# A graph network on one core: the last gather of a group covers 96 partitions, and SyncE fetches the other 32 rows

### Which function is being tuned?

```python
# layer 0: message of an edge, summed at its destination
message = concatenate([x[src], x[dst], edge_feat], axis=1)
message = gamma * normalise(relu(message @ W_msg + b_msg)) + beta
agg     = segment_sum(message, dst)           # + node_feat
x       = layernorm(x + agg + node_feat)
# layer 1
e = relu(concatenate([x[src], x[dst]], -1) @ Wm1 + bm1) @ Wm2 + bm2
m = segment_sum(e * edge_attr_96, dst)
x = layernorm(x + relu(concatenate([x, m], -1) @ Wu1 + bu1) @ Wu2 + bu2)
```

### Which lines change?

From group 28 of the first layer and group 2 of the second, up to the one before the last, the last gather of a group (slot 4, tile 4) covers partitions 0 to 95. SyncE loads the 32 indices of partitions 96 to 127 into a row of SBUF, reads them into registers, eight ahead of each batch, and issues 32 transfers of one row each, eight in each of the first four steps of the group. The reader of slot 4 waits for them as well: the store in the first layer, TensorE in the second. A few semaphores of VectorE's are merged, without other effect on the order.

```diff
+    SIDE, SIDE_STEPS = 32, 4
+    OWN, SIDE_LOAD = P - SIDE, SIDE // SIDE_STEPS
+    SIDE_FROM = (FILL + NCH, 2)
...
+            def load_side_indices(i):
+                sp.sem_inc(turn, 1)
+                with nc.allow_non_contiguous_dma(reason="32 single indices of a group"):
+                    sp.dma_start(side_idx[:, :], src_v[bass.ds(i, 1), OWN:, TG - 1:TG].rearrange("a p t -> a (p t)")).then_inc(side_idx_in, 16)
+
+            def load_side_rows(k, i, j):
+
+                if j == 0:
+                    before = (G - 1 - SIDE_FROM[0]) * k - SIDE_FROM[k]
+                    sp.wait_ge(side_idx_in, 16 * (before + k + 1) + 16 * i)
+                    sp.sem_inc(turn, 1)
+                p = SIDE_LOAD * j
+                named = f"side{k}_{i}_" if isinstance(i, int) else f"side{k}_"
+                regs = [sp.alloc_register(f"{named}{p + m}") for m in range(SIDE_LOAD)]
+                sp.load(regs, side_idx[0:1, p:p + SIDE_LOAD])
+                for m in range(SIDE_LOAD):
+                    row = sp.snap(regs[m], donate=True, min_val=0, max_val=N - 1)
+                    sp.dma_start(grows[OWN + p + m:OWN + p + m + 1, STEPS - 1, (ST - 1) * C:], srows[k][bass.ds(row, 1), :])\
+                      .then_inc(side_in[k], 16)
+                if j == SIDE_STEPS - 1:
+                    load_side_indices(i + 1)
...
-            def queue_group(i):
+            def queue_group(i, side=False):
                 for j in range(STEPS):
+                    if side and j == STEPS - 1:
+                        sp.wait_ge(side_in[0], 16 * SIDE * (1 - SIDE_FROM[0]) + 16 * SIDE * i)
+                        sp.sem_inc(turn, 1)
                     enqueue(i, j, True)
+                    if side and j < SIDE_STEPS:
+                        load_side_rows(0, i, j)
...
-            def refill(i, first, end, store, more):
+            def refill(i, first, end, store, more, side=True):
...
+                    if side and j < SIDE_STEPS:
+                        load_side_rows(1, i - 1, j)
...
-                with pool.Fori(EARLY * (1 - k), G) as i:
+                def gather_group(i, side=False):
...
+                            rows_ = OWN if side and j == STEPS - 1 and t == ST - 1 else P
                             pool.indirect_dma_start(
-                                out=grows[:, j, t * C:(t + 1) * C], out_offset=None, in_=srows[k],
-                                in_offset=bass.IndirectOffsetOnAxis(ap=idx[:, j, t:t + 1], axis=0)).then_inc(gathered[j], 16)
+                                out=grows[0:rows_, j, t * C:(t + 1) * C], out_offset=None, in_=srows[k],
+                                in_offset=bass.IndirectOffsetOnAxis(ap=idx[0:rows_, j, t:t + 1], axis=0)).then_inc(gathered[j], 16)
+
+                with pool.Fori(EARLY * (1 - k), SIDE_FROM[k]) as i:
+                    gather_group(i)
+                with pool.Fori(SIDE_FROM[k], G - 1) as i:
+                    gather_group(i, True)
+                gather_group(G - 1)
...
                 pe.wait_ge(gathered[j], 16 * ST * (G - EARLY + 1) + 16 * ST * i)
+                if j == STEPS - 1 and not (isinstance(i, int) and (i < SIDE_FROM[1] or i == G - 1)):
+                    pe.wait_ge(side_in[1], 16 * SIDE * (1 - SIDE_FROM[1]) + 16 * SIDE * i)
```

More of the change, by code:

```diff
@@ L165, in build_gnn @@
         grows = sb("grows", [P, STEPS, STC])
+        side_idx = sb("side_idx", [1, SIDE], I32)
         onehot = sb("onehot", [P, STEPS, ST * P])
@@ L216, in build_gnn @@
         ce_ready, ce_done, wc1_ready = sem("ce_ready"), sem("ce_done"), sem("wc1_ready")
-        ea_in, ea_hi, ea_rest, ea_mid, ea_split, eaT_done, eaT_sb = (sem(n) for n in (
-            "ea_in", "ea_hi", "ea_rest", "ea_mid", "ea_split", "eaT_done", "eaT_sb"))
+        ea_in, ea_part, ea_split, eaT_done, eaT_sb = (sem(n) for n in ("ea_in", "ea_part", "ea_split", "eaT_done", "eaT_sb"))
         a_he, a_relu, a_bn, turn, a_mv = (sem(n) for n in ("a_he", "a_relu", "a_bn", "turn", "a_mv"))
         first_rows = [sem(f"first_rows{g}") for g in range(EARLY)]
-        xn_scaled, xn_added, xn_done = (sem(n) for n in ("xn_scaled", "xn_added", "xn_done"))
+        xn_step, xn_done = sem("xn_step"), sem("xn_done")
         class EdgeSems:
@@ L248, in build_gnn @@
         P_out = sem("P_out")
+        side_idx_in = sem("side_idx_in")
+        side_in = [sem(f"side_in{k}") for k in range(2)]
         general_known = sem("general_known")
@@ L262, in build_gnn @@
         s_in = [sem(f"s_in{m}") for m in range(len(S_PARTS) - 1)]
-        y_scaled, y_added, y_ready = (sem(n) for n in ("y_scaled", "y_added", "y_ready"))
+        y_added, y_ready = sem("y_added"), sem("y_ready")
         h1_out = [sem(f"h1_out{b}") for b in range(2)]
@@ L477, in _ @@
             sp.dma_start(sums[0][N:NR, :], zeros[:, 0:C1]).then_inc(L0.sums_out, 16)
-            with sp.Fori(FILL + NCH, G - 1) as i:
-                queue_group(i)
+            load_side_indices(SIDE_FROM[0])
+            with sp.Fori(SIDE_FROM[0], G - 1) as i:
+                queue_group(i, True)
             for j in range(STEPS):
@@ L583, in refill @@
                         store_end(i - 3)
-            refill(1, True, False, False, True)
-            refill(2, False, True, False, True)
+                    if side and j < SIDE_STEPS:
+                        load_side_rows(1, i - 1, j)
+            refill(1, True, False, False, True, False)
+            refill(2, False, True, False, True, False)
+            load_side_indices(SIDE_FROM[1])
             with sp.Fori(3, G - 1) as i:
@@ L1519, in split_high @@
                 after(dve, eaT_done, m)
-                step(nc.vector.tensor_copy(ea9[:, :, 0, :, :], beside(eas[:, :, :])), ea_hi, m + 1)
-                nc.vector.tensor_tensor(ea_r[:, :, :], eas[:, :, :], ea9[:, :, 0, 0, :], ALU.subtract).then_inc(ea_rest, 1)
+                step(nc.vector.tensor_copy(ea9[:, :, 0, :, :], beside(eas[:, :, :])), ea_part, 3 * m + 1)
+                nc.vector.tensor_tensor(ea_r[:, :, :], eas[:, :, :], ea9[:, :, 0, 0, :], ALU.subtract).then_inc(ea_part, 1)
             def split_rest(m):
-                dve.wait_ge(ea_rest, m + 1)
-                step(nc.vector.tensor_copy(ea9[:, :, 1, :, :], beside(ea_r[:, :, :])), ea_mid, m + 1)
+                dve.wait_ge(ea_part, 3 * m + 2)
+                step(nc.vector.tensor_copy(ea9[:, :, 1, :, :], beside(ea_r[:, :, :])), ea_part, 3 * m + 3)
                 nc.vector.tensor_tensor(ea9[:, :, 2, :, :], beside(ea_r[:, :, :]), ea9[:, :, 1, :, :], ALU.subtract)\
@@ L1593, in add_features @@
                 xt, ht = x_all[0:NP, bass.ds(i * C, C)], h_all[0:NP, bass.ds(i * C, C)]
-                step(nc.vector.tensor_tensor(ht, ht, rows[:, 0, :], ALU.mult), xn_scaled, i + 1)
-                step(nc.vector.tensor_tensor(xt, xt, ht, ALU.add), xn_added, i + 1)
+                step(nc.vector.tensor_tensor(ht, ht, rows[:, 0, :], ALU.mult), xn_step, 2 * i + 1)
+                step(nc.vector.tensor_tensor(xt, xt, ht, ALU.add), xn_step, 2 * i + 2)
                 nc.vector.tensor_tensor(xt, xt, rows[:, 1, :], ALU.add).then_inc(xn_done, 1)
@@ L1806, in norm_stats @@
                     last = nc.vector.bn_stats(ln_bn[b][:, j, :], y_ch[b][:, j * C:(j + 1) * C])
-                step(last, norm_step, 3 * c + 1)
+                step(last, norm_step, 4 * c + 2)
                 dve.sem_inc(turn, 1)
@@ L1810, in norm_stats @@
                     last = nc.vector.bn_aggr(ln_mv[b][:, j, :], ln_bn[b][:, j, :])
-                step(last, norm_step, 3 * c + 2)
+                step(last, norm_step, 4 * c + 3)
                 nc.vector.tensor_scalar(ln_mv[b][:, :, 1], ln_mv[b][:, :, 1], EPS, None, ALU.add).then_inc(norm_eps, 1)
@@ L1816, in norm_scale @@
                 dve.wait_ge(norm_root, c + 1)
-                step(nc.vector.reciprocal(ln_rs[b][:, :], ln_rs[b][:, :]), norm_step, 3 * c + 3)
+                step(nc.vector.reciprocal(ln_rs[b][:, :], ln_rs[b][:, :]), norm_step, 4 * c + 4)
                 nc.vector.scalar_tensor_tensor(ln_nb[b][:, :], ln_mv[b][:, :, 0], -1.0, ln_rs[b][:, :], ALU.mult, ALU.mult)\
@@ L1826, in message_sums @@
                 step(nc.vector.tensor_tensor(y3, s_all[:, c * CH:(c + 1) * CH, 0:C], rows[:, 0, :].unsqueeze(1).to_broadcast([NP, CH, C]), ALU.mult),
-                     y_scaled, c + 1)
+                     norm_step, 4 * c + 1)
                 dve.wait_ge(y_added, 2 * c + 2)
```

### What does the profiler show before the change?

One profiled execution on the slowest core, in us unless ns is written; L12 is line 12 of the kernel. 1 busy time (PEld: TensorE's weight loads), 2 busy tenths in 40 slices (PEclk: granted clock), 3 DMA queues, 4 the chain that ended last, 5 costly groups with the idle time before them and its releaser, 6 DMA issues.

```text
span 8003.1 us, 200076 instructions
## 1 busy us (share of the span) xinstructions
PE 6839.2 (85%) x67998; PEld 6511.8 (81%) x67998; DVE 3750.8 (47%) x8909; ACT 3411.7 (43%) x6092; POOL 5965.2 (75%) x6307
## 2 busy tenths in 40 slices
PE   7777789999999977777678888888888888888888
PEld 7666679999999977777678888888888888888887
DVE  1699977776777744444442232322323232222222
ACT  3577766666666644444332222222222222222222
POOL 7777777777777777777657777777777777777776
PEclk9999999999999988887779999999999999999999
DMA  5433345555555544444333333333333333333332
GB/s 149 128 104 102 97 124 151 151 153 150 152 152 152 151 124 123 124 123 124 117 95 84 84 84 84 85 84 83 85 83 85 84 83 85 84 84 84 84 84 75
DMA packets 802167, 866.86 MB, mean 108 GB/s; under 512 B 425500, under 2 KB 699128, under 8 KB 801878
## 3 DMA queue, kind: packets, MB, share of 16 engines
q0 software_dynamic: 200000, 307.60, 16.1%
q1 hardware_dynamic: 431566, 361.05, 15.5%
q10 hardware_dynamic: 170562, 197.71, 8.9%
HBM read 673.25 MB, written 192.45 MB: 108 GB/s over the span
## 4 chain that ended last, share of the span: by engine, by line
POOL 66%; issue 26%; DMA 6%; PE 1%; POOLq 1%; SPq 0%; DVE 0%; ACT 0%; ACTq 0%; DVEq 0%
POOL grows L675 65%; DMA grows<-source_rows,idx 3%; DMA idx<-in_src 3%; POOL x_all L644 1%; PE ps L713 0%; SPq L455 0%; DMA h_rows<-xs 0%; POOLq L666 0%; PE ps L697 0%; POOLq L673 0%; ACT xT L1070 0%; DMA proj_w<-in_L_gnn_W_msg 0%; DMA h_all<-sums 0%; DMA source_rows<-u_st 0%; SPq L446 0%
## 5 line engine op out<-in xcount | busy, mean ns | idle before, releaser
L675 POOL DMA_INDIRECT grows<-source_rows,idx x6175 | 5843.9, 946 | 1959.4 <-issue 1852.8
L831 PE MATMUL ps<-hm,onehot 128*128 128x97 f32 (+1 forms) x12500 | 1720.5, 287 | 242.1 <-ACT hm L1227 242.0
L831 PEld LDWEIGHTS ps<-hm,onehot 128*128 128x128 f32 x12500 | 1586.1, 202 | 260.2 <-ACT hm L1227 258.6
L984 PE MATMUL ps<-onehotT,win 128*96 128x128 bf16 x9375 | 1128.6, 233 | 538.7 <-DMA grows<-source_rows,idx 532.6
L1653 DVE TENSOR_TENSOR hm<-ps,pre 128x480 f32<-128x480 f32 x625 | 411.2, 658 | 2495.8 <-PE ps L994 2495.8
L1186 ACT COPY onehotT<-ps 128x640 bf16<-128x640 bf16 x1252 | 857.4, 685 | 1407.4 <-PE ps L823 1345.1
L984 PEld LDWEIGHTS ps<-onehotT,win 128*96 128x96 bf16 x9375 | 955.8, 134 | 611.5 <-issue 457.2
L986 PE MATMUL ps<-ident,grows 128*96 128x128 f32 x6250 | 1411.9, 311 | 0.0
L1579 DVE TENSOR_TENSOR onehot<-ps,rel 128x640 f32<-128x640 f32 x1254 | 1030.9, 822 | 211.6 <-PE ps L831 164.8
L1366 ACT ACTIVATE heT<-ps 96x640 f32<-96x640 f32 x625 | 437.0, 699 | 1492.2 <-PE ps L986 1492.2
L1156 ACT ACTIVATE heT<-ps,cols 96x640 f32<-96x640 f32 x1251 | 961.9, 789 | 184.6 <-DVE ea L1526 160.9
(11 more groups left out here) (189 smaller groups left out, 6405.2 us busy)
## 6 DMA issues: line engine op xcount, KB each, us to landing
pre<-gathered_queue ACTq DMA_DIRECT2D x625, 240.0 KB
pre<-in_edge_attr SPq DMA_DIRECT2D x625, 240.0 KB
gathered_queue<-grows SPq DMA_DIRECT2D x610, 240.0 KB
grows<-source_rows,idx POOLq DMA_INDIRECT x6175
idx<-in_src SPq DMA_DIRECT2D x1235, 2.5 KB
eas<-in_edge_attr ACTq DMA_DIRECT2D x251, 50.0 KB
h_all<-h_rows SPq DMA_DIRECT2D x250, 48.0 KB
source_rows<-u_st SPq DMA_DIRECT2D x40, 234.4 KB
```

The source lines that it names most:

```text
L675: pool.indirect_dma_start(out=grows[:, j, t * C:(t + 1) * C], out_offset=None, in_=srows[k], in_offset=bass.IndirectOffsetOnAxis(ap=idx[:, ...
L831: last = nc.tensor.matmul(ps[:, 6, 0:WIDTH[k]], onehot[:, j, t * P:(t + 1) * P], hm[:, j, t, 0:WIDTH[k]], start=False, stop=(j == STEPS - ...
L984: nc.tensor.matmul(o, win[:, m * C:(m + 1) * C], onehotT[:, j, t * P:(t + 1) * P], start=(m == 0), stop=False)
```

### How fast was the old version?

| what | value |
|---|---|
| median of 3 runs | 8004.44 us (8002.86 to 8007.78) |
| profiled execution, its own time | 8004.89 us |
| its span in the trace | 8003.1 us |
| Pool busy | 5965.2 us (75%) |
| TensorE matmuls busy | 6839.2 us (85%) |
| VectorE busy | 3750.8 us (47%) |
| ScalarE busy | 3411.7 us (43%) |
| core's DMA engines busy, 400 to 3000 us / 3350 to 7950 us | 50% / 35% |

### What did the forecast say?

Pool's gather issue was taken to bound both layers; 218 shortened gathers would save 22 to 44 us, likeliest 35 us, with SyncE's added work just fitting at no cost, giving 7970 us, range 7950 to 8060 us.

### Did it help?

The edit cost 12.7% of the run time.

The changed kernel takes 9018.74 us (9010.56 to 9028.03, 4 runs) against 8004.0 us (8002.86 to 8007.78, 4 runs), ratio 1.1266, 95% interval 1.1252 to 1.128. Its profiled execution spans 9026.3 us.

A forecast was written before the change was run, and what follows sets the result against it.

The forecast's parts named there:

- Bursts cost nothing and only a mean over 31 us does: SyncE's queue, second layer: indices load nearly a group ahead, so only mean work above 31 us a group would cost time.
- 29 to 34 us: SyncE's work in a second-layer group after the change, against 14 us before and 31 us available; expected just to fit.
- a few more: SyncE's four register reads a group: a few us on top of 13 to 16 us for 32 one-row transfers.
- 3 us for each window: SyncE, second layer: three window transfers behind a DRAM register read, some 3 us each, beside ten transfers costing 5 us.
- The forecast's worst case: Second layer: SyncE needs about 33 us, 122 groups lose about 2 us each, kernel about 8230 us; chance of slower 0.25.
- 0.10 to 0.20 us: Pool, both layers: saving per gather cut to 96 rows; 22 to 44 us over 218 gathers, 35 us likeliest.
- faster by over 0.2%: Whole kernel: the outcome given a chance of 0.62.
- Pool's issue bounds both layers: Both layers: Pool's gather issue sets the pace, about 31.2 us for a group of 25; the wait chain is 66% Pool.
- The first layer has room for SyncE's rows: SyncE, first layer: ten other transfers take about 5 us, so the added row transfers fit into a group.

### Why was the prediction wrong?

**The outcome.** The forecast was 7970 us, faster; the kernel took 9018.74 us against 8004.0 us. The main cause is a loop of waits between SyncE and TensorE in the second layer, on top of more work than SyncE's queue can do in a group. A group went from 31.4 to 39.7 us. With the same 32 row transfers sent to a spare tile for which TensorE does not wait it took 33.6 us. So 2.2 of the 8.3 us are SyncE's work and 6.1 us, three quarters, are the loop; SyncE's queue waited 6.5 us a group in the changed kernel and for no engine with the rows unread.

**"Bursts cost nothing and only a mean over 31 us does": this step failed, and with it the forecast.** It priced SyncE's new work by its sum in a group alone, not by when it is issued and who waits for it. It holds for the indices, which Pool reads nearly a group later. It was not asked of the rows, which TensorE needs at the end of the same group, while SyncE sends a batch only after its wait for the slot that TensorE has just used. After the last batch SyncE has nothing it may do but wait: a landing of 1.4 us, TensorE's work on slot 4, then VectorE; and TensorE in turn waits until SyncE has gone through four steps. Such a loop costs even a queue with time to spare: with 16 rows a group instead of 32, about 26 us of work, the kernel was still 3.5% slower (ratio 1.0349); with these 16 rows issued one step earlier it was level with the kernel before (1.0002), and with 16 unread rows too (1.0001). With all 32 rows the earlier place left it 9.3% slower (1.0933): SyncE's work is then longer than Pool's period, and part of the loop's waits stayed, 4.2 us a group.

**A second price inside the loop was not seen: TensorE's clock.** In one group of the changed kernel's trace its granted clock was 0.50, the 1.2 GHz level, after 12 us of idle time and through 8.4 us of work on slot 4; the ten matmuls of one product took 2.08 us there and 1.10 us a step later. That is among the worst groups. Over 116 groups the work on slot 4 took 7.1 us on the mean and that on any other slot 4.5 us, so the clock costs about 2.6 us a group. With 16 rows the idle time was half as long and this price the same, 7.3 against 4.5 us. The Trainium skill, "TensorE: Matmul & The Clock Gate", Part 1, says that "the default state is throttled, and activity releases the throttle"; the trace agrees with it, 0.50 behind the wait and 0.95 in the 9.6 us after. How much of the whole loss goes with these 2.6 us was not isolated.

**SyncE's work: "29 to 34 us", expected just to fit.** It measured 33.6 us and does not fit into 31.2. The transfers were priced well: 0.41 us each, 13 us for 32. The reads around them, "a few more", came to 4.3 us: four reads of eight indices at 0.72 us each plus a gap of some 0.2, and the indices' own transfer at 0.6. What is left of the 33.6 us for the old work is about 16 us, where the forecast put 14, although its 3 us for each window already held one of the ten transfers that it counted apart. The total lay inside the stated 29 to 34 us, but its upper part was set aside without a row for it. The forecast's worst case, SyncE's pace at 33 us and a kernel of about 8230 us, is near the kernel with unread rows, 8281.17 us (8021.07 us before on that chip), though the stated range ended at 8060 us, short even of that case. As the bad end for the real change it was 790 us too low, since the loop was not in it. The Trainium skill, "DMA: Bandwidth & Descriptors", section "Latency and other measured facts", gives a floor of about 600 ns for such a read (`tensor_load`). The reads from DRAM agree, 0.63 us for a window's base and 1.32 us for the read ahead of it, and so does the one of eight indices from SBUF, 0.72 us; a read of four indices took 0.50 us, and there the measurement decides.

**The gain: "0.10 to 0.20 us" for each shortened gather.** This term of the sum was mis-sized too: it is 0.02 us. A gather of 96 rows takes 0.92 us where one of 128 takes 0.94, and one of 16 takes 0.86. With five gathers of each group shortened, nobody fetching the rows left out, Pool saved 0.013 us per 32 rows, part of the gain being lost in the gather behind. For 218 gathers that is 3 us, not 35 us: in the changed kernel Pool's gathers were 2.1 us shorter in all. That the busy time has a fixed part was said; that it is nine tenths of it was not, and no row of the kernel before, where all these gathers have 128 rows, could bear a number for it. So the change could not have reached "faster by over 0.2%", 16 us, even at no price. The Trainium skill, "Perfetto Trace Analysis", section "DMA Instruction — SWDGE (GPSIMD)", says that the profiler's end of such a transfer is the end of descriptor generation and not of the data movement; the short gathers agree so far as moved bytes hardly change the duration.

**What held.** Pool's issue bounds both layers of the kernel before. The first layer has room for SyncE's rows: with them it ended within 0.5 us of its old time.

### What carries over to other kernels?

Before work is moved to an idle queue, follow who waits for its last piece and what that queue does until then: if the consumer's progress also releases the queue, the two are in a loop, and the sum of latencies round it has to fit into the period, not only the queue's work. Place such work one step ahead of the wait that it feeds; here that alone turned 3.5% slower into level with 16 rows a group, while with 32 rows, where the work is longer than the period, it gave back only a quarter of the loss. And measure how the cost to be saved depends on size before paying for it: one run with 16 to 112 rows would have shown a gain of about 3 us, and not 35.

### What did the runs show of the hardware that was not expected?

- An indirect gather's time on Pool hardly depends on its rows (384 bytes each): 0.94 to 0.95 us for 128, 0.93 for 112, 0.92 for 96, 0.91 for 64, 0.87 for 32 and 0.86 for 16, with 0.30 us between two in every case.
- A one-row transfer with its address in a register takes 0.41 us from start to start on SyncE's queue, 0.23 us of it the transfer's issue; two register-addressed transfers of 125 partitions start 0.50 us apart in the kernel before.
- A read of a group's window base on SyncE holds its queue for two loads in turn, 1.32 and 0.63 us, with gaps some 2.6 us in all.
- A read of indices from SBUF into registers holds SyncE's queue for 0.50 us with four indices and 0.72 us with eight.
- Behind an idle time of 11.9 us on the mean, TensorE's next step took 7.1 us where others took 4.5; behind one of 6.1 us it took 7.3 us.
